# Leaving out the absent halo tiles of a sliding-window attention block, and spreading the preparation of the second FFN stage

**Trace summary.** The page is one execution under the profiler, slowest core; times in us unless marked ns, Lnnn a source line. Parts: engine busy times, 40 slices in busy tenths (PEclk is TensorE's granted clock), DMA queues, the critical chain, the costliest instruction groups (busy, mean ns, idle before and its releaser), DMA issues.

```text
span 1758.2 us, 29659 instructions; the slowest of 8 cores (1750.2 to 1758.2 us)
## 1 busy us (share of the span) xinstructions
PE 1661.3 (94%) x11588; PEld 746.1 (42%) x11588; DVE 1003.3 (57%) x1619; ACT 713.9 (41%) x1010; POOL 333.9 (19%) x374
## 2 busy tenths in 40 slices
PE   3899999998999999988779999999999999999997
PEld 2344444443444444444334444444444444444443
DVE  3567788887888888988252433524435344352322
ACT  4354667675666666666331321313213132131211
POOL 2033344443444443445200000000000000000000
PEclk9899999999999999999989999999999999999999
DMA  9530346374553522256632342333323333233102
GB/s 225 86 90 13 97 67 131 63 100 88 102 116 73 115 55 67 63 155 199 220 134 78 132 108 92 113 83 132 99 93 120 84 132 92 101 117 88 49 0 84
DMA packets 132323, 178.26 MB, mean 101 GB/s; under 512 B 69088, under 2 KB 101984, under 8 KB 129376
## 3 DMA queue, kind: packets, MB, share of 16 engines
q1 hardware_dynamic: 126528, 136.53, 27.1%
q0 software_dynamic: 5664, 39.85, 11.5%
HBM read 133.36 MB, written 67.11 MB: 114 GB/s over the span
## 4 chain that ended last, share of the span: by engine, by line
PE 86%; DVE 6%; DMA 3%; issue 3%; ACT 2%; SPq 0%; DVEq 0%; ACTq 0%
PE ps L585 25%; PE ps L565 24%; PE ps L546 12%; PE ps L538 6%; PE ps L440 5%; PE ps L503 5%; PE ps L474 4%; PE ps L484 3%; DVE neg_sb L658 2%; DMA cl_sb<-ctx 1%; DMA xnT_sb<-xn_sb 1%; PE ps L518 1%; PE ps L463 1%; DVE neg_sb L661 1%; ACT pT_sb L782 1%
## 5 line engine op out<-in xcount | busy, mean ns | idle before, releaser
L565 PE MATMUL ps<-x2T_sb,w_sb 128*128 128x512 bf16 x1952 | 425.2, 381 | 22.9 <-ACT ha_sb L818 22.9
L782 ACT ACTIVATE pT_sb<-ps 128x1024 bf16<-128x1024 f32 x320 | 327.0, 1022 | 221.7 <-PE ps L484 179.2
L859 POOL TENSOR_TENSOR pT_sb<-pT_sb,masks_sb 128x512 bf16<-128x512 bf16 (+1 forms) x320 | 307.7, 962 | 500.8 <-ACT pT_sb L782 500.7
L658 DVE TENSOR_REDUCE neg_sb<-ps 128x2 f32<-128x1024 f32 x256 | 311.0, 1215 | 92.7 <-PE ps L440 92.4
L565 PEld LDWEIGHTS ps<-x2T_sb,w_sb 128*128 128x128 bf16 x1952 | 191.5, 98 | 255.3 <-ACT ha_sb L818 23.4
L585 PE MATMUL ps<-w2a_sb,hb_sb 128*128 128x512 bf16 x1024 | 226.2, 379 | 0.0
L719 DVE TENSOR_TENSOR f_sb<-ps,b_sb 128x1024 f32<-128x1024 f32 x32 | 39.2, 1224 | 302.2 <-PE ps L585 302.2
L546 PE MATMUL ps<-xnT_sb,wk_sb 128*128 128x512 bf16 x576 | 150.7, 389 | 5.1 <-ACT kT_sb L793 1.7
L538 PE MATMUL ps<-wv_sb,xnT_sb 128*128 128x512 bf16 x576 | 148.5, 385 | 6.8 <-DMA xnT_sb<-xn_sb 4.9
L585 PEld LDWEIGHTS ps<-w2a_sb,hb_sb 128*128 128x128 bf16 x1024 | 100.2, 98 | 120.9
L546 PE MATMUL ps<-xnT_sb,wq_sb 128*128 128x512 bf16 (+1 forms) x576 | 133.4, 358 | 8.3 <-DVE v_sb L690 0.8
(11 more groups left out here) (82 smaller groups left out, 1477.6 us busy)
## 6 DMA issues: line engine op xcount, KB each, us to landing
x_sb<-x SPq DMA_DIRECT2D x64, 512.0 KB, 4.9
ctx<-cx_sb SPq DMA_DIRECT2D x64, 256.0 KB, 2.4
cl_sb<-ctx SPq DMA_DIRECT2D x32, 512.0 KB, 5.5
x<-x_sb SPq DMA_DIRECT2D x32, 512.0 KB, 3.0
xo_sb<-x SPq DMA_DIRECT2D x32, 512.0 KB, 3.9
o<-f_sb SPq DMA_DIRECT2D x32, 512.0 KB, 2.9
w1b<-w POOLq DMA_DIRECT2D x8, 1024.0 KB, 10.1
w2b<-w POOLq DMA_DIRECT2D x8, 1024.0 KB, 9.3
```

Source lines behind the costliest of these rows:

```text
L565: mm = pe.matmul(ps_h[n % 4], w1[:, ci * 1024 + e8 * 128:ci * 1024 + e8 * 128 + 128], x2T[:, e8 * 512:e8 * 512 + 512], start=(e8 == 0), st ...
L658: v.reduce_max(nb[:, 2 * p:2 * p + 2], ps_S.rearrange("p (h k) -> p h k", h=2), axis=AX, negate=True)._wait_ge(s_S, pair_no(u, p)).then_in ...
L782: a.activation(pT[u % 2][:, 1024 * p:1024 * p + 1024], ps_T, ACT.Exp)._wait_ge(s_T, pair_no(u, p)).then_inc(s_ex, 1)
L859: g.tensor_tensor(part, part, mask, op=ALU.mult)._wait_ge(s_ex, pair_no(u, p)).then_inc(s_mk, 1)
```

**Timings so far.**

| what | value |
|---|---|
| time, median of 3 runs | 1758.11 us (1756.64 to 1759.68) |
| the profiled execution's own time | 1759.74 us |
| its span, slowest core | 1758.2 us (all cores 1750.2 to 1758.2) |
| TensorE matmul busy | 1661.3 us, 94% |
| VectorE busy | 1003.3 us, 57% |
| ScalarE busy | 713.9 us, 41% |
| GpSimd busy | 333.9 us, 19% |
| TensorE's longest single wait: L565 (`h` chunks of the first FFN stage) for the ScalarE eviction L818 | 22.9 us |

**Task.**

```python
x = x + layernorm(attn(layernorm(x), Wq, bq, Wk, bk, Wv, bv))   # |i - j| <= 256, softmax over the band
x = x + layernorm(relu(layernorm(x) @ W1 + b1) @ W2 + b2)       # 1024 -> 4096 -> 1024
```

**Patch.** The second half of each sequence is laid out backwards, so that the missing halo is tiles 0 and 1 on every core. Those two tiles are neither loaded, normalised nor projected, and scores and values skip them (`FIRST = 2`); the multiplication by the validity vector goes, with the memsets that restored the ones. The prelude has three normalising rounds in place of four, and six more x tiles are issued at the start in place of four. The layer norms of the groups from the fifth on stand ten slots earlier (`lead`). In the first FFN stage the four preparations are spread over the 20 chunks that it still computes, five chunks to each; before, they were counted from the 32, so that the first one and half of the second stood ahead of the first chunk. Semaphore counts are shifted to suit.

```diff
 TOK = 4096
-HT = TOK + 512
-NKT = HT // 128
+HT = TOK + 256
+FIRST = 2
+NKT = FIRST + HT // 128
...
+def first_key(g, i):
+    return max(i, FIRST - 4 * g)
...
+def tiles_of(g):
+    return range(max(FIRST, 4 * g), 4 * g + 4)
...
+    return [p for t in tiles_of(g) for p in halves(("v", t, half))]
+
+
+BATCHES = [(2, 2), (4, 2), (6, 2)] + [(4 * g, 4) for g in range(2, NGRP)]
...
-    return (norm(0) + turned(0) + norm(1) + turned(1) + norm(2) + kq(0, 0) + kq(0, 1) + turned(2) + norm(3) +
-            kq(0, 2) + turned(3) + kq(1, 0) + kq(1, 1))
+    return (norm(0) + turned(0) + norm(1) + kq(0, 0) + kq(0, 1) + turned(1) + norm(2) +
+            kq(0, 2) + turned(2) + kq(1, 0) + kq(1, 1))
...
+            lead = 10 if w > 1 else 0
             for i in range(4):
                 t = 4 * g + i
-                extra[s0 - 26 + 5 * i].append(("l0", t))
-                extra[s0 - 25 + 5 * i].append(("l1", t))
-                extra[s0 - 9 + 2 * i].append(("ap", t))
-                extra[s0 - 7 + 2 * i].append(("tr", t))
-            extra[s0 - 10] += [("rs", BATCH_OF[4 * g]), ("nm", BATCH_OF[4 * g])]
+                extra[s0 - lead - 26 + 5 * i].append(("l0", t))
+                extra[s0 - lead - 25 + 5 * i].append(("l1", t))
+                extra[s0 - lead - 9 + 2 * i].append(("ap", t))
+                extra[s0 - lead - 7 + 2 * i].append(("tr", t))
+            extra[s0 - lead - 10] += [("rs", BATCH_OF[4 * g]), ("nm", BATCH_OF[4 * g])]
...
-            if s + 1 < NST:
-                k = i // 8
-                if i % 8 == 0:
+            step_of, m = (i - len(H_EARLY), 5) if s == 0 else (i, 8)
+            if s + 1 < NST and step_of >= 0:
+                k, r = divmod(step_of, m)
+                if r == 0:
                     order.append(("ld", s + 1, k))
-                if i % 8 == 3:
+                if r == m // 2:
                     order += [(step, s + 1, k) for step in PREP[:4]]
-                if i % 8 == 7:
+                if r == m - 1:
                     order += [(step, s + 1, k) for step in PREP[4:]]
...
                 if p < 4:
-                    work = [(4 * g + p, run) for run in ring_runs(4 * g + p, 4)]
+                    skip = first_key(g, p) - p
+                    work = [(4 * g + p, run) for run in ring_runs(4 * g + p + skip, 4 - skip)]
...
-                for t in PAIR_TILES[p]:
+                tiles = [t for t in PAIR_TILES[p] if 4 * g + t >= FIRST]
...
-                for d in range(5):
-                    t = qi + d
+                first = first_key(g, qi)
+                for t in range(first, qi + 5):
                     col = (2 * PAIR_OF[t] + hd) * 512 + 128 * qi
                     vs = (4 * g + t) % VRING * VW + 65 * head
                     mm = pe.matmul(ps_V[hd][:, 65 * qi:65 * qi + 65], pT[u % 2][:, col:col + 128],
-                                   v_sb[:, vs:vs + 65], start=(d == 0), stop=(d == 4))
-                    if d == 0 and k == 0:
+                                   v_sb[:, vs:vs + 65], start=(t == first), stop=(t == qi + 4))
...
-                        a, m = (0, 512) if name[0] == "k" else ((qts[0] - 4 * g + 2) * 128, 128 * len(qts))
+                        a = (qts[0] - 4 * g + 2) * 128 if name[0] == "q" else (tiles_of(g)[0] - 4 * g) * 128
+                        m = 128 * len(qts if name[0] == "q" else tiles_of(g))
...
+                    n = 128 * (4 - first_key(g, p) + p)
+                    v.reduce_max(nb[:, 2 * p:2 * p + 2], ps_S.rearrange("p (h k) -> p h k", h=2)[:, :, 0:n],
...
-                part = slot[:, 520 * hv:520 * hv + 520]
-                if t in (0, 1, NKT - 2, NKT - 1):
-                    i = t if t < 2 else t - NKT + 4
-                    v.tensor_scalar(part, part, valid[:, i:i + 1], None, op0=ALU.mult)._wait_ge(
-                        s_jv, emptied[name][1]).then_inc(s_one, 1)
-                if t in (VRING, VRING + 1):
-                    v.memset(part.rearrange("p (h d) -> p h d", d=65)[:, :, 64:65], 1.0).then_inc(s_one, 1)
...
-        for t in range(4):
-            sp.dma_start(x_sb[t][:], x_d[128 * t:128 * t + 128, :]).then_inc(s_x[t], 16)
-        for dst, src in ((bk, bk_d), (bq, bq_d), (ident, ident_d), (masks, masks_d), (b1, b1_d), (valid, valid_d)):
+        def load_x(t):
+            sp.dma_start(x_of(t)[:], x_d[128 * (t - FIRST):128 * (t - FIRST) + 128, :]).then_inc(x_loaded(t)[0], 16)
+
+        for t in range(FIRST, 4):
+            load_x(t)
+        for dst, src in ((bk, bk_d), (bq, bq_d), (ident, ident_d), (masks, masks_d), (b1, b1_d)):
             sp.dma_start(dst[:], src[:, :]).then_inc(s_const, 16)
-        for t in range(4, 8):
-            sp.dma_start(xe[t - 4][:], x_d[128 * t:128 * t + 128, :]).then_inc(s_xe[t - 4], 16)
+        for t in range(4, 10):
...
-        xs = np.zeros((HT, E), np.float32)
-        valid = np.ones((128, 4), np.float32)
-        if h == 0:
-            xs[256:] = x[b, 0:HT - 256]
-            valid[:, 0:2] = 0.0
-        else:
-            xs[:HT - 256] = x[b, SEQ - (HT - 256):SEQ]
-            valid[:, 2:4] = 0.0
+        xs = np.ascontiguousarray(x[b, :HT] if h == 0 else x[b, SEQ - HT:][::-1])
```

More of the change, by code:

```diff
@@ L64, in vee @@
 def vee(g, half):
-    return [p for t in range(4 * g, 4 * g + 4) for p in halves(("v", t, half))]
-BATCHES = [(0, 2), (2, 2), (4, 2), (6, 2)] + [(4 * g, 4) for g in range(2, NGRP)]
+    return [p for t in tiles_of(g) for p in halves(("v", t, half))]
+BATCHES = [(2, 2), (4, 2), (6, 2)] + [(4 * g, 4) for g in range(2, NGRP)]
 BATCH_OF = {t: n for n, (t0, m) in enumerate(BATCHES) for t in range(t0, t0 + m)}
@@ L104, in slot_order @@
     for c in range(4, 8):
-        parts += kq(0, c) + kq(1, c) + late[4 * (c - 4):4 * (c - 3)]
+        parts += kq(0, c) + kq(1, c) + late[len(late) * (c - 4) // 8 * 2:len(late) * (c - 3) // 8 * 2]
     spread(parts, 6, 25)
@@ L207, in build_program @@
     b2_d = nc.dram_tensor("b2", [128, E], F32, kind="ExternalInput")
-    valid_d = nc.dram_tensor("valid", [128, 4], F32, kind="ExternalInput")
     masks_d = nc.dram_tensor("masks", [128, 512], BF16, kind="ExternalInput")
@@ L234, in build_program @@
     b2 = place("b2_sb", [128, E], F32)
-    valid = place("valid_sb", [128, 4], F32)
     eps = place("eps_sb", [128, 1], F32)
@@ L324, in build_program @@
     s_jv = sem("pj_emptied_by_vector")
-    s_one = sem("v_edge_done")
     s_S = sem("scores_filled")
@@ L406, in turned_x @@
     def turned_x(g):
-        return [(s_ta, 4 * g + 4), (s_tv, 4 * g + 4)] if g < 2 else [
+        return [(s_ta, 4 * g + 2), (s_tv, 4 * g + 2)] if g < 2 else [
             (s_xt[g % 3][i], 16 * (g // 3 + g % 3 // 2)) for i in range(4)]
@@ L418, in x_loaded @@
     def x_loaded(t):
-        return (s_xe[t - 4], 16) if 4 <= t < 8 else (s_x[t % 4], 16 * max(1, t // 4))
+        if 4 <= t < 8:
+            return s_xe[t - 4], 16
+        return s_x[t % 4], 16 * max(1, t // 4 - (1 if t % 4 < FIRST else 0))
     def tensor_program(pe):
-        pe.wait_ge(s_const, 16 * 6)
+        pe.wait_ge(s_const, 16 * 5)
         pe.wait_ge(s_set, 5)
@@ L449, in tensor_program @@
                 t, half = it[1], it[2]
-                if t >= 2:
-                    pe.wait_ge(s_tv if half else s_ta, t - 1)
-                pe.wait_ge(s_ap, t + 1)
+                if t >= 4:
+                    pe.wait_ge(s_tv if half else s_ta, t - 3)
+                pe.wait_ge(s_ap, t - 1)
                 for c in range(4):
@@ L477, in tensor_program @@
                         mm._wait_ge(s_ex, pair_no(u, p) - 1)
-                for t in PAIR_TILES[p]:
+                tiles = [t for t in PAIR_TILES[p] if 4 * g + t >= FIRST]
+                for t in tiles:
                     a, b = q_range(t)
@@ L485, in tensor_program @@
                                        kT[rows, ks:ks + 128], qT[rows, qs:qs + 128 * (b + 1 - a)],
-                                       start=False, stop=(t == PAIR_TILES[p][-1]))
+                                       start=False, stop=(t == tiles[-1]))
                 mm.then_inc(s_T, 1)
@@ L494, in tensor_program @@
                     pe.wait_ge(*emptied[("v", 4 * g + 7, 1 if j >= 4 else 0)])
-                    if g in (0, 2, NQUAD - 1) and j % 4 == 0:
-                        pe.wait_ge(s_one, {0: 2, 2: 6, NQUAD - 1: 10}[g] + j // 2)
                 if qi == 0 and u > 0:
                     pe.wait_ge(s_cx, 2 * u + hd - 1)
-                for d in range(5):
-                    t = qi + d
+                first = first_key(g, qi)
+                for t in range(first, qi + 5):
                     col = (2 * PAIR_OF[t] + hd) * 512 + 128 * qi
@@ L503, in tensor_program @@
                     mm = pe.matmul(ps_V[hd][:, 65 * qi:65 * qi + 65], pT[u % 2][:, col:col + 128],
-                                   v_sb[:, vs:vs + 65], start=(d == 0), stop=(d == 4))
-                    if d == 0 and k == 0:
+                                   v_sb[:, vs:vs + 65], start=(t == first), stop=(t == qi + 4))
```

(59 more changed lines are left out.)

**Estimate beforehand.** TensorE, busy 94% of the span, was taken to bound the kernel in all three places changed. Terms of 23 + 7 + 12 + 2 = 44 us off 1758.1 gave 1714 us, range 1703 to 1730.

**Effect.** Faster: a run takes 2.2% less time than it did.

The changed kernel takes 0.978 of the time of the kernel before (95% interval 0.9760 to 0.9799). Of 1758.4 us that is 1719.7 us, 38.7 us less. The profiled execution took 1720.35 us, its slowest core 1718.8 us. TensorE is busy 1642.9 us (96% of the span), VectorE 987.2, ScalarE 707.7 and GpSimd 333.9 us. In the median of the eight cores the span fell from 1754.2 to 1715.6 us.

A forecast was written before the change was run, and what follows sets the result against it.

The forecast's parts named there:

- The removed matmuls: Absent tiles of group 0: 25 us of K, value, turning, score and PV matmuls fall away on TensorE, counted as 23 us.
- The start: Before the turning matmuls, TensorE stands 26.3 us; two x tiles and one normalising round fewer should give 7 us.
- The reason given for a small term: At the start, 7 us is less than the round itself: DMA engines, full from 40 to 60 us, still bring weights.
- The second stage's preparation: First FFN stage: spreading the preparations halves TensorE's 22.9 us wait for a ScalarE eviction, 12 us gained; first load stays slow.
- The earlier layer norms: The earlier normalising was said to add perhaps 2 us to the gain.
- the strongest way to slower: VectorE paces first units, so removed matmuls give nothing; four preparations stall TensorE 28 against 22.9 us: 1763 us; slower 0.02.

**Why the sum was nearly right and two of its terms were not.**

The change gained 38.7 us (0.978 of 1758.4), where 44 were forecast. No single cause carries it; the two largest are the spread preparation of the second FFN stage and the removed matmuls. Undone one at a time, its parts give back these times:

| undone or put back alone | measured |
|---|---|
| the spread preparation of the second FFN stage | 12.5 us |
| the removed matmuls, on TensorE alone | 11.8 us |
| the two x loads in front of the constants | 4.8 us |
| the earlier layer norms | 0.0 us |
| the rest of 38.7, by difference | 9.6 us |

The interval of each ratio is 3 to 5 us to either side. In the median span of the eight cores the same four are 12.6, 12.1, 5.2 and 1.7 us.

The four terms of the forecast, as measured, come to some 32.5 us: 11.8 for the matmuls, 8.2 for the start (4.8 for the loads, 3.4 by difference), 12.5 for the preparation and none for the layer norms. The other 6.2 us come from nothing that was forecast. They made up for about half of what the matmul term was too large by, so that 44 came as near to 38.7 as it did is partly luck.

**The removed matmuls: forecast 23 us, measured 11.8.** The prediction took 25 us of work and nearly all of it as gain, because TensorE was busy 39.2 of 40 us a little later. That step failed twice. The price was too high: it read the durations from a stretch part of which ran at a granted clock of 0.83. With all of them put back, the groups of matmuls concerned are 19.5 us longer (values 6.9, K 5.9, scores and PV 6.2, turning 0.5). And work taken out was not time gained: TensorE's busy time fell by 13.4 us and the time by 11.8, since what remained ran slower and waited more. On all eight cores TensorE was granted 1.00 from 60 to 80 us with the matmuls put back, and 0.83 to 0.92 without them, when it waited more just ahead of that stretch. From core to core of one kernel, a lower clock there went with 0.6 to 2.8 us more for the first eight units, so the clock is a part of the missing gain and not all of it. How the rest divides between waits and matmuls that overlap was not settled.

**The start: forecast 7 us, measured 8.9.** By that much ScalarE's first copy of the transposed maxima, at the end of the start, came earlier with the removed matmuls put back (48.1 us, not 57.0); without them it came at 45.8, and those 2.3 us belong to the matmul term. The reading was right, constants queueing behind x and one normalising round fewer, and the size a little too small. The two loads are 5.5 us of it. That leaves 3.4 us by difference, which I put down to the round that is gone; the round alone was not tried. The reason given for a small term, full DMA engines from 40 to 60 us, did not hold the gain back: they were as full there after the change (a share of 1.05, and 1.03 before), and 1 MB less in front still went through to the end nearly whole (4.8 us).

**The second stage's preparation: forecast 12 us, measured 12.5.** The argument held. Before, ScalarE's eviction stood behind two context loads and TensorE waited 22.9 us in one piece; with the four preparations spread over the 20 chunks, it waits 13.5 us in three. Over the eight cores these waits were 22.9 to 25.4 us before, 10.8 to 14.0 after, and 21.6 to 23.1 with the old places put back. The first load stays as slow (16.9 us, 16.1 before), as expected. It shares the DMA engines with four weight loads: with those held back it took 7.4. That did not help, because the fourth load then met them, and the time stayed at 0.9785 of before.

**The earlier layer norms: forecast 2 us, measured none.** The prediction gave no row for this term. Before, one wait of 4.9 us for a late transposed tile stood on the slowest core, and one of 0.4 us on another. With the norms back in their later places three cores had waits of 0.4 to 1.2 us, and the part of attention where the shift acts took the median core 651.1 us instead of 650.9. If the term stood for that wait, it counted as the kernel's what one core in eight had.

**VectorE as the pace of the first units,** the strongest way to slower: with TensorE's work as before and VectorE's 9.8 us lighter, that part was 3.7 us shorter on the slowest core, 2.8 of them less TensorE busy time. TensorE paced it, but for some 2 us: a core of the kernel before that ran there at the full clock, with TensorE equally busy, still took 1.9 us longer, and TensorE waited 5.2 us for VectorE in the first two units against 2.5.

**What stays open** is part of the remainder. Some 3.4 us of 9.6 are the normalising round, by difference, and 3.7 lie in the first units, about half of it TensorE's clock (0.95 before, 1.00 with the same matmuls after the shorter start) and half its waits for VectorE, whose heavier work was not put back alone; about 2.5 us have no cause that a run singled out. Taking the parts as additive is itself an assumption.

**To carry to other kernels.**

Take the summed durations of removed matmuls as an upper bound of the gain (19.5 us here, for 11.8), read them where the clock is full, and look at what keeps TensorE busy just ahead of a stretch: taking work out of a part that already waits can lower the clock there, as it did here. A short load that one engine's queue stands behind is worth placing away from bulk loads, but check where the bulk goes instead; here it only met the next short load. Before counting a wait as gain, see whether the other cores have it too.

**What the hardware showed.**

Matmuls that computed nothing useful kept TensorE's clock up: busy 12.1 of 12.3 us, the next 10 us were granted 1.00, and busy 9.7 of 12.5 us, 0.69. No rule follows from these two: in the kernel before, TensorE was busy 11.0 to 11.1 us of such a stretch on every core, and the next 10 us were granted from 0.66 to 1.00. A context load of 512 KB took 16.9 us beside four weight loads of 1 MB each, and 5.1 to 7.4 us while those were held back.
